# Perceiver block with the score-side context loaded transposed and unnormalised

### What does this kernel compute?

```python
# cross-attention: 16 heads of 64
lat = layernorm(layernorm(x), ln_l_w, ln_l_b)
ctx = layernorm(context, ln_c_w, ln_c_b)
q, k, v = lat @ Wq, *split(ctx @ Wkv)
attn = softmax(clip(q @ k.T * 64**-0.5, -11, 11))
x = x + (attn @ v) @ Wo + bo
# causal self-attention with rotary embedding, 16 query heads, 4 key heads
x = x + self_attention(layernorm(x))
# feed-forward with the one expert of 8 that has the largest logit
x = x + moe(layernorm(x))
```

### What was edited?

The host hands in two more arrays: the context transposed (`ctx_t`) and its feature 0 by token (`ctx_0`). From the second pair on, each batch's transposed context is loaded unnormalised into `xraw`, which is the memory that held the second context buffer; GpSimd subtracts feature 0 of each token from the other 127, in four rounds, and row 0 receives each token's standard deviation. ScalarE and VectorE split the result. `M` is centred over the features once, so the mean drops out of the scores, and the exponential multiplies by each token's `rstd`. The normalised context by token is still made for the product with the probabilities; both batches now use one buffer for it. The steps of loads, statistics and normalisations move. The value projection of the self-attention is written as four products of half height in place of two from a doubled operand (`h_twice` is gone), and the first iteration's start is reordered.

```diff
-XT1_SLOTS = (3, 4, 5, 6)
-XT0_SLOTS = (14, 15, 16, 17)
+SUB1_SLOTS, SUB0_SLOTS = (6, 10, 12, 13), (17, 19, 21, 23)
+LOW1_SLOTS, LOW0_SLOTS = (8, 13, 14, 15), (19, 21, 23, 25)
-STATS0 = {0: (0, 3), 1: (3, 4), 4: (4, 8), 6: (8, 10), 7: (10, 13)}
-STATS1 = {12: (0, 2), 13: (2, 5), 14: (5, 8), 18: (8, 10), 19: (10, 13)}
-AGGR0, AGGR1 = 8, 20
-NORM0, NORM1 = (9, 10, 12, 13), (20, 21, 23, 24)
+STATS0, AGGR0, NORM0 = {8: (0, 5), 9: (5, 8), 10: (8, 13)}, 12, (12, 13, 14, 16)
+STATS1, STATS1_NEXT, AGGR1_NEXT, NORM1_NEXT = {23: (0, 3), 25: (3, 5)}, {0: (5, 13)}, 1, (1, 2, 3, 3)
...
+        xraw = ctx[1][:, :, :].rearrange("p t d -> p (t d)")
+        xraw_tiles = xraw.rearrange("p (n t) -> p t n", t=TILES)
+        def home(B):
+            return int(B == 1)
+        def round_of(r, *tensors):
+            tiles, n = tiles_of(r), 128 if r < ROUNDS - 1 else TAIL
+            return [x[:, tiles.start:tiles.stop, 0:n] for x in tensors]
+        def load_raw(sp, B):
+            sp.dma_start(xraw[1:128, :], ctx_t[bass.ds(B, 1), 1:128, :].rearrange("o d c -> d (o c)")).then_inc(xraw_in, 16)
+        def load_deviations(sp, B):
+            sp.wait_ge(std_ready, B - 1)
+            settle(sp)
+            sp.dma_start(xraw[0:1, :].rearrange("o (n t) -> o n t", t=TILES), std[:, :]).then_inc(xraw_in, 16)
+        def load_x0(sp, B, r):
+            cols = slice(512 * r, min(512 * r + 512, CONTEXT))
+            sp.dma_start(x0[1:128, 0:cols.stop - cols.start],
+                         ctx_0[B, cols].partition_broadcast(127)).then_inc(x0_in, 16)
...
+        def subtract_x0(pool, B, r):
+            k, [raw] = ROUNDS * (B - 2) + r, round_of(r, xraw_tiles)
+            if r == 0:
+                pool.wait_ge(xraw_in, 32 * (B - 1))
+            pool.wait_ge(x0_in, 16 * (k + 1))
+            t, n = raw.shape[1:]
+            nc.gpsimd.tensor_tensor(raw, raw, x0[:, 0:t * n].rearrange("p (t n) -> p t n", t=t), ALU.subtract).then_inc(sub_ready, 1)
...
# ScalarE
+                def high_raw(B, r):
+                    raw, hi = round_of(r, xraw_tiles, xt_hi[B % 2])
+                    act.wait_ge(sub_ready, ROUNDS * (B - 2) + r + 1)
+                    act.wait_ge(scores_ready, (B - 1) * TILES)
+                    nc.scalar.copy(hi, raw).then_inc(xt_hi_ready, 1)
...
-                    if it.tiles and i == (8 if it.first else 3):
+                    if it.tiles and i == (8 if it.first else 5):
                         high_xh(2 * p + 1, 1)
                     if it.prep and i == 18:
                         high_xh(2 * n, 0)
...
-                            nc.scalar.activation(e_buffer(it.parity, i)[0:m, :], score_ps[i % 2][0:m, :], ACT.Exp).then_inc(exp_ready, 1)
+                            b, t = divmod(i, TILES)
+                            scale = rstd[(2 * p + b) % 4][0:m, t:t + 1] if p > 0 else 1.0
+                            nc.scalar.activation(e_buffer(it.parity, i)[0:m, :], score_ps[i % 2][0:m, :], ACT.Exp, scale=scale).then_inc(exp_ready, 1)
...
# VectorE
+                def low_raw(B, r):
+                    raw, hi, lo = round_of(r, xraw_tiles, xt_hi[B % 2], xt_lo[B % 2])
+                    dve.wait_ge(xt_hi_ready, B * ROUNDS + r + 1)
+                    nc.vector.tensor_tensor(lo, raw, hi.bitcast(f32), ALU.subtract).then_inc(xt_lo_ready, 1)
...
-                    if it.tiles and i == (9 if it.first else 4):
+                    if it.tiles and i == (9 if it.first else 6):
                         low_xh(2 * p + 1, 1)
-                    if it.prep and i == 19:
+                    if it.prep and i == 20:
                         low_xh(2 * n, 0)
...
# TensorE
-                        if it.tiles and i in it.xt1_slots:
-                            k = it.xt1_slots.index(i)
+                        if it.first and i in FIRST_XT1_SLOTS:
+                            k = FIRST_XT1_SLOTS.index(i)
                             transpose_context(it, f"xt1_{k}", 2 * p + 1, 1, k)
-                        if it.prep and i in XT0_SLOTS:
-                            k = XT0_SLOTS.index(i)
-                            transpose_context(it, f"xt0_{k}", 2 * n, 0, k)
...
                         for b in range(2):
-                            last = nc.tensor.matmul(bank_a[:, 256 * b:256 * b + 256], h_twice[:, b, :, :].rearrange("p two n -> p (two n)"), wv,
-                                                    start=True, stop=True)
+                            for half in range(2):
+                                on = slice(64 * half, 64 * half + 64)
+                                last = nc.tensor.matmul(bank_a[on, 128 * b:128 * b + 128], h_t[0][:, b * TOKENS:(b + 1) * TOKENS],
+                                                        of_heads[:, :, half, :], start=True, stop=True)
```

More of the change, by code:

```diff
@@ L112, in __init__ @@
         self.order_b, self.base_b = self.uses(B_FIRST, [(back, B_BACK, 2, PAIRS), (front, B_FRONT, 1, PAIRS),
-                                                        (tiles and not self.first, B_TILES, 1, PAIRS - 1), (prep, B_PREP, 0, PAIRS - 1)])
+                                                        (prep, B_PREP, 0, PAIRS - 1)])
     def uses(self, first, parts):
@@ L181, in perceiver_kernel @@
         var_eps = sb("var_eps", [128, TILES])
-        rstd = sb("rstd", [128, TILES])
+        rstd = [sb(f"rstd{i}", [128, TILES]) for i in range(4)]
+        std = sb("std", [128, TILES])
+        x0 = sb("x0", [128, 512])
         xq = sb("xq", [128, DIM])
-        zf = sb("zf", [128, DIM])
         zt = sb("zt", [128, PT])
@@ L245, in latent_stats, with row_sums @@
             nc.vector.tensor_scalar(z_ve[:, :], z_mv[:, 1:2], 1.0 + EPS, EPS * EPS, ALU.mult, ALU.add).then_inc(z_stats_ready, 1)
-        def row_sums(dve, b, n, first, end):
+        def row_sums(dve, B, first, end):
+            b = home(B)
             if first == 0:
-                dve.wait_ge(ctx_loaded[b], 32 * n + 32)
+                dve.wait_ge(ctx_loaded[b], 32 * max(B, 1))
             for t in range(first, end):
@@ L602, in iteration @@
                     p, n, r, s = it.p, it.p + 1, it.p - 1, it.p - 2
[L603 to L609, removed]
+                    B0, B1 = 2 * n, 2 * p + 1
                     if it.prep and not it.first:
[L611 removed]
+                        sp.wait_ge(q_hi_ready, 4 * n)
                         settle(sp)
@@ L617, in iteration @@
                                      x_pairs[bass.ds(r, 1), :, :].rearrange("o t d -> t (o d)")).then_inc(res_in, 16)
-                        reciprocals(2 * r + 1, 1)
-                    if it.prep:
-                        context_free(1, p)
-                        load_context(sp, 1, n)
+                        next_x0(B1, 0)
+                        sp.wait_ge(xt_lo_ready, ROUNDS * (B1 - 2))
+                        settle(sp)
+                        load_raw(sp, B1)
+                        load_deviations(sp, B1)
+                        sums_down(2 * r + 1, 1)
+                    if it.front:
+                        reciprocals(2 * r + 1)
+                        next_x0(B1, 1)
+                    if it.prep:
+                        context_free(B1 if it.front else 0)
+                        load_context(sp, B0)
+                    if it.first:
+                        sp.wait_ge(b_drained, it.b("n3"))
+                        settle(sp)
+                        sp.dma_start(kept_sb[:, :], kept).then_inc(kept_in, 16)
+                    if it.front:
+                        next_x0(B1, 2)
+                        next_x0(B1, 3)
                     if it.back:
@@ L625, in iteration @@
                         sp.dma_start(out_pairs[bass.ds(s, 1), :, :].rearrange("o t d -> t (o d)"), y_out[:, :]).then_inc(stored, 16)
-                    if it.tiles and p < LAST:
-                        reciprocals(2 * p, 0)
+                    if it.prep:
+                        next_x0(B0, 0)
+                        if it.first:
+                            context_free(1)
+                        else:
+                            sp.wait_ge(xt_lo_ready, ROUNDS * (B0 - 2))
+                            settle(sp)
+                        load_raw(sp, B0)
+                        load_deviations(sp, B0)
+                    if it.tiles and p < LAST:
+                        sums_down(2 * p, 0)
+                    if it.prep:
+                        next_x0(B0, 1)
+                    if it.tiles and p < LAST:
+                        reciprocals(2 * p)
+                    if it.prep:
+                        next_x0(B0, 2)
+                        context_free(B0)
+                        load_context(sp, B0 + 1)
+                        next_x0(B0, 3)
                 def tail():
@@ L662, in iteration @@
                             row_norm(1, s, res[it.parity])
-                        if it.prep and i == 2:
+                        if it.prep and not it.first and i == 2:
                             normalise_latents(pool, n)
@@ L679, in iteration @@
```

(63 more changed lines are left out.)

157 lines of the change are left out of this document (92 added, 65 removed).

### Where does the old version spend its time?

The page is one execution under the profiler, slowest core; times in us unless marked ns, Lnnn a source line. Parts: engine busy times, 40 slices in busy tenths (PEclk is TensorE's granted clock), DMA queues, the critical chain, the costliest instruction groups (busy, mean ns, idle before and its releaser), DMA issues.

```text
span 1597.4 us, 22902 instructions
## 1 busy us (share of the span) xinstructions
PE 1554.5 (97%) x7926; PEld 1266.8 (79%) x7926; DVE 1367.2 (86%) x2588; ACT 1146.7 (72%) x1482; POOL 708.4 (44%) x708
## 2 busy tenths in 40 slices
PE   6999999999999999999999999999999999999996
PEld 5877787887888778888888878878788788778875
DVE  6888997989989798897989989798897988978785
ACT  4676777767777777777767777777777777777663
POOL 5544434445534555334445334554345544344112
PEclk9999999999999999999999999999999999999998
DMA  3111110111110111110111100111100111000000
GB/s 127 58 38 35 38 35 3 38 36 38 35 39 2 37 38 35 40 34 3 38 36 38 35 15 26 37 38 35 39 16 22 38 35 40 34 3 16 18 1 4
DMA packets 21109, 50.72 MB, mean 32 GB/s; under 512 B 4185, under 2 KB 12674, under 8 KB 20610
## 3 DMA queue, kind: packets, MB, share of 16 engines
q1 hardware_dynamic: 20994, 49.25, 9.2%
HBM read 47.95 MB, written 1.17 MB: 31 GB/s over the span
## 4 chain that ended last, share of the span: by engine, by line
PE 64%; DVE 21%; ACT 8%; issue 6%; DMA 0%; POOL 0%; ACTq 0%; POOLq 0%; DVEq 0%
PE out_ps L1355 23%; PE score_ps L1355 23%; DVE p_lo L978 8%; PE bank_a L1530 4%; ACT p_hi L773 3%; DVE expo L1225 2%; PE bank_b L1411 2%; PE bank_a L1599 2%; DVE xh_lo L1003 1%; PE bank_b L1519 1%; DVE q_lo L1029 1%; DVE xt_lo L997 1%; ACT L896 1%; ACT L836 1%; ACT q_hi L842 1%
## 5 line engine op out<-in xcount | busy, mean ns | idle before, releaser
L896 ACT ACTIVATE expo<-score_ps 128x1024 f32<-128x1024 f32 (+1 forms) x416 | 427.6, 1028 | 263.4 <-PE score_ps L1355 262.4
L978 DVE TENSOR_TENSOR p_lo<-expo,p_hi 128x1024 fp32r<-128x1024 f32 (+1 forms) x416 | 548.3, 1318 | 17.0 <-ACT p_hi L773 16.3
L773 ACT CAST p_hi<-expo 128x1024 fp32r<-128x1024 f32 (+1 forms) x416 | 434.2, 1044 | 48.3 <-DVE expo L1225 37.0
L1225 DVE TENSOR_SCALAR expo<-expo 128x1024 f32<-128x1024 f32 (+1 forms) x416 | 330.9, 795 | 96.3 <-ACT expo L896 96.2
L288 POOL TENSOR_SCALAR ctx<-ctx,neg_mean,rstd 128x127 f32<-128x127 f32 (+1 forms) x416 | 335.9, 820 | 3.5
L1355 PE MATMUL score_ps<-q_hi,xt_hi 128*128 128x512 f32 (+1 forms) x832 | 296.4, 438 | 1.4 <-DVE q_lo L1070 1.4
L1355 PE MATMUL out_ps<-p_hi,xh_hi 128*128 128x512 f32 (+1 forms) x832 | 264.5, 399 | 16.4 <-DVE p_lo L978 9.9
L1355 PE MATMUL score_ps<-q_lo,xt_hi 128*128 128x512 f32 (+1 forms) x832 | 260.3, 394 | 0.0
L1355 PE MATMUL out_ps<-p_lo,xh_hi 128*128 128x512 f32 (+1 forms) x832 | 258.8, 393 | 0.0
L1355 PE MATMUL score_ps<-q_hi,xt_lo 128*128 128x512 f32 (+1 forms) x832 | 258.7, 392 | 0.0
L1355 PE MATMUL out_ps<-p_hi,xh_lo 128*128 128x512 f32 (+1 forms) x832 | 257.8, 391 | 0.0
(11 more groups left out here) (324 smaller groups left out, 1868.5 us busy)
## 6 DMA issues: line engine op xcount, KB each, us to landing
ctx<-in_ctx SPq DMA_DIRECT2D x32, 768.0 KB
shared<-recip_row SPq DMA_DIRECT2D x30, 512.0 KB, 3.5
kept_sb<-in_kept SPq DMA_DIRECT2D x1, 1412.0 KB, 6.1
shared<-in_project SPq DMA_DIRECT2D x1, 1090.0 KB, 5.0
ctx<-in_ctx SPq DMA_DIRECT2D x32, 32.5 KB
xq<-in_x SPq DMA_DIRECT2D x16, 64.0 KB, 4.0
kept_sb<-in_values SPq DMA_DIRECT2D x1, 1024.0 KB, 9.4
res<-in_x SPq DMA_DIRECT2D x16, 64.0 KB, 3.7
```

Of the source, the lines that this page charges most:

```text
L773: nc.scalar.copy(p_hi[i % P_BUFFERS][0:m, :], e_buffer(parity, i)[0:m, :]).then_inc(p_hi_ready, 1)
L896: nc.scalar.activation(e_buffer(it.parity, i)[0:m, :], score_ps[i % 2][0:m, :], ACT.Exp).then_inc(exp_ready, 1)
L978: nc.vector.tensor_tensor(p_lo[k][0:m, :], e_buffer(parity, i)[0:m, :], p_hi[k][0:m, :].bitcast(f32), ALU.subtract).then_inc(p_lo_ready, 1)
L1225: nc.vector.tensor_scalar(e, e, float(np.exp(-CLIP)), float(np.exp(CLIP)), ALU.max, ALU.min).then_inc(clipped, 1)
```

### How long did it take before?

| What | Value |
|---|---|
| Time, median of 3 (lowest to highest) | 1598.75 us (1598.69 to 1600.05) |
| The profiled execution: its own time, its span | 1599.22 us, 1597.4 us |
| TensorE busy (matmul) | 1554.5 us, 97% of the span |
| VectorE busy | 1367.2 us, 86% |
| ScalarE busy | 1146.7 us, 72% |
| GpSimd busy | 708.4 us, 44% |
| Granted TensorE clock | nine tenths or more of full speed in all slices but the last |
| Chain that ended last | PE 64%, DVE 21%, ACT 8%, issue 6% |

### What was expected?

TensorE was taken to set the pace (99.13 of 100 us busy), VectorE next. 1598.75 us, less 62 for removed transpositions, plus 25 for waits and the denser VectorE, gave 1562 us, range 1538 to 1596.

### Did it help?

Slower: a run takes 72.3% more time than it did.

| | before | after |
|---|---|---|
| Time, median (lowest to highest) | 1599.4 us (1598.69 to 1600.22) | 2756.74 us (2753.91 to 2758.26) |
| Ratio (95% interval) | | 1.7229 (1.7206 to 1.7252) |
| Span of the profiled execution | 1597.4 us | 2755.9 us |

A forecast was written before the change was run, and what follows sets the result against it.

The forecast's parts named there:

- everything added lies off TensorE: Subtraction goes to GpSimd, 168 us in all; splits only read other memory; VectorE pays indirectly, 20 to 30 us.
- free in the mean: GpSimd's added subtraction, 5.6 us per batch, 168 us in all, lifts it from 44% to some 58% busy, at no cost.
- GpSimd's two long chains in each iteration: B1's square root and normalisations before step 5, and steps 12 to 17: TensorE waits 1 to 2 us per pair.
- its rival that they come a step late: GpSimd's chains a whole step late at two places per iteration: 75 us, about 1612 us; slower overall had chance 0.13.
- 25 us in all: Charge for TensorE's waits at GpSimd's two tight places, together with the denser VectorE, over the whole run.
- only read other memory: Splits of the transposed context on ScalarE and VectorE stay and merely change their source; no cost was given.
- VectorE's surcharge: VectorE slowed beside GpSimd's two-operand work: 20 to 30 us more over the run, to about 91% of the shorter span.
- Two shares that the prediction gives: Busy shares after the change: GpSimd some 58%, VectorE about 91% of the shorter span.
- The gain of 62 us on TensorE: Context transpositions leave TensorE's stream: 30 batches lose 13 each, 390 at 0.159 us, 62 us saved.
- priced at nothing: The value projection on TensorE keeps its count of columns, so its rewriting was given no cost.

### Why was the prediction wrong?

**The main cause was not in it at all.** The prediction put the change at 1562 us by saying that everything added lies off TensorE; it priced the added work of GpSimd and VectorE and gave the new transfers no term, without a reason. The kernel took 2756.7 us, 1157 us more than before, and 946 of these 1157 us are the transfers': the two loads that write partitions 1 to 127 ran on one DMA engine of 16, by the busy share of 0.06 to 0.07 at 23 to 26 GB/s while no other load was under way. Each block of feature 0 took 12.5 us to arrive, and the transposed context some 36 us, or 41 to 44 us with such a block ahead of it. With nothing changed but these loads cut into 15 and 112 partitions, the large piece of the context landed in 5.2 us, that of feature 0 in 3.1 us, and the time went from 2756.7 to 1810.4 us, at the same 100.7 MB. A part of that is the clock: TensorE was idle 231 us instead of 1059 us, its granted clock rose from 0.80 to 0.97 of full speed in the mean, and its busy time fell from 1697.2 to 1581.1 us for the same 7600 matmuls. The Trainium skill, "DMA: Bandwidth & Descriptors", section "Why a DMA increments its semaphore by 16 and not by 1", says that a transfer is split over the largest number of engines up to 16 that divides the slowest dimension on both sides, and names 127 partitions as a case that gets one. The trace agrees: a busy share of 0.06 to 0.07, one engine's part of 16.

**Why it cost the whole kernel and not only GpSimd.** All transfers are issued from SyncE, in order. The 4 KB of sums, which the change does not touch, landed after 21.1 us instead of 1.6 us, and VectorE waited for them 758 us in all. ScalarE waited 607 us for the subtraction that GpSimd could not start, and TensorE 566 us for the split of the probabilities on VectorE. VectorE and ScalarE work in order too, so a wait in a side task holds the exponentials, and TensorE idles. Being off TensorE is no protection where the same in-order engines feed it.

**That GpSimd's added work is "free in the mean" failed.** With the slow loads mended the kernel still took 211 us more than before. Cutting the subtraction to one column returned 50 us. Cutting also the normalisation to one column and reading the rows in order returned 133 us together, and leaving out 9 of 13 normalising instructions of each batch as well brought 1603 us, so 207 of the 211 us. The normalisation was in the kernel before too, so this is no bill of the added work; it shows that in these runs the time follows the length of GpSimd's chains. The prediction named the right place, GpSimd's two long chains in each iteration, and its rival that they come a step late; it expected TensorE to wait 1 to 2 us in each pair, charged 25 us in all, and had 75 us as the worst case. With the loads mended TensorE was idle 231 us against 43 us before, some 12 us more in each pair. Moving the steps that wait did not help (1826.9 us): 40.8 us of TensorE's waits went at one product and 42.1 us appeared at the next, but GpSimd's square roots also took 52 us longer there, so the part of the positions stays open. So does the part of the shared buffer: both batches now use one for the context by token, and GpSimd stood idle 374.8 us ahead of its square roots, against 54.5 us before; no run gave the second buffer back.

**That the splits "only read other memory" was mis-sized.** Rows of 13 tiles are interleaved, so a round is read at every 52nd byte: 1.08 us on VectorE and 1.11 us on ScalarE for a median round, where the same data in order took 0.68 and 0.62 us. With the rows in order the kernel was 40 us faster; GpSimd's subtraction, which reads them too, has a share in that (187.2 to 157.1 us of its time).

**VectorE's surcharge was mis-sized.** The prediction allowed 20 to 30 us. In the kernel with the loads mended, VectorE was busy 1513.8 us against 1367.2 us before, 147 us more. Some 48 us are the splits of the transposed context (72.7 to 121.0 us). Of the rest, the clip takes 34 us, and the split of the normalised context another 34 us, its mean rising from 1879 to 3052 ns because it now runs beside GpSimd's subtraction and product. With the subtraction cut to one column, one split of each pair was back at 1.88 us, and the other, beside the product, stayed at 2.97 us. The Trainium skill, "SBUF — State Buffer", section "Who interferes with whom", says that a VectorE instruction with two inputs in SBUF contends with a GpSimd instruction that reads SBUF. The trace agrees: 1.88 us alone, 2.97 us beside the product. Two shares that the prediction gives do not follow from its own terms (GpSimd would be at 56% of 1562 us, not 58%, and VectorE at 89%, not 91%); neither enters its sum.

**The gain of 62 us on TensorE appears in no run.** The transpositions are gone, and the groups that were removed had summed to some 62 us. In the run that came closest to the kernel before, the one at 1603 us, TensorE's busy time was 1526.5 us against 1554.5 us, 28 us less, and its idle time had grown from 43 to 75 us. The value projection, which the prediction priced at nothing, is not what ate the gain: its group took 9.9 us there against 15.4 us before. The likely reason is how the 62 us were read: the busy times of groups overlap, and TensorE's add up to some 2075 us in the kernel before, where the engine was busy 1554.5 us. How much TensorE would gain with no waits at all was not measured.

### What carries over to other kernels?

Price every new transfer by the number of partitions it writes as well as by its bytes: leaving out one row of 128 made a load some seven times slower here than in two pieces of 15 and 112 partitions (36 against 5.2 us), and what was queued behind it paid. In a kernel whose engines all work in order, a helper's mean share says little; add up its longest chain between two steps that wait, with the durations that its instructions have beside their neighbours. And before trusting a saving read as the busy time of a pipelined group, ask what that engine's total is worth without it: here groups of 62 us took 28 us off the total.

### What did the runs show of the hardware that was not expected?

- A load to 127 partitions ran at the busy share of one DMA engine of 16, at 23 to 26 GB/s; of the same rows as 15 and 112 partitions the larger piece landed in 5.2 us instead of about 36 us.
- Issuing got slower too: behind such a load, SyncE spent 20.27 us issuing the next small transfer, and 9.2 us in the median of 30, against 0.52 us with the load spread.
- A GpSimd normalisation of one column took 676 ns in the mean against 848 ns for 127 columns; their shortest were 332 and 451 ns. The number of instructions weighs more than their columns in that chain.
- A VectorE split with two inputs in SBUF took 1.88 us alone and 2.97 us where it started beside GpSimd's product.
- Reading fp32 at a step of 52 bytes took ScalarE 1113 ns instead of 617 ns, and VectorE 1083 ns instead of 682 ns, for a median round of 512 columns.
- The exponential with a scale for each row took 1117 ns in the mean, without one 1028 ns.
